# Gate weights prepared inside the projection loop instead of ahead of it

## What was changed

The loads of wg and wo are issued later, behind Wq and the next x group. The gate's preparation is cut into four parts (gate_part) that TensorE runs at the end of steps 0 to 3 of the first loop, each behind xg_read, since they share the bank pS[1] with x_logits; the VectorE and ScalarE pieces between them move into steps 1 to 4, and x_logits of steps 1 to 4 waits for them. The bias of the logits gets a product of its own in step 3. The wide copies of the two biases move to another tile. Besides, the logits of a batch wait for their own sum (lgx_set) instead of the later one, and in the experts ScalarE no longer waits for idx_ready ahead of the first three scalings.

```diff
...
         P = [sb(f"P{i}", [128, 3, 4 * LQ]) for i in range(2)]
         P += [room[:, i * 12 * LQ:(i + 1) * 12 * LQ].rearrange("p (c n) -> p c n", c=3) for i in range(2)]
         woT = P[0][:].rearrange("p c n -> p (c n)")[:, 0:2 * D].rearrange("p (k n) -> p k n", k=2)
-        mean_of, xgT, bo_wide = P[1][:, 0, 0:128], P[1][:, 0, 128:128 + LQ], P[0][:, 1, 64:64 + 2 * LQ].rearrange("p (k n) -> p k n", k=2)
-        bv_wide = P[0][:, 2, 0:2 * LQ].rearrange("p (k n) -> p k n", k=2)
+        mean_of, xgT, bo_wide = P[1][:, 0, 0:128], P[1][:, 0, 128:128 + LQ], P[1][:, 1, 0:2 * LQ].rearrange("p (k n) -> p k n", k=2)
+        bv_wide = P[1][:, 2, 0:2 * LQ].rearrange("p (k n) -> p k n", k=2)
         O = sb("O", [128, 4 * LQ])
         nm = sb("nm", [LQ, H])
         mm_wide = sb("mm", [LQ, 128], BF16)
...
                 sp.dma_start(q_of(b, slice(ROWS, ROWS + 2), slice(0, H)), mT[:]).then_inc(mrow_loaded[b % 2], 16)
 
             x_group(0)
-            sp.wait_ge(mean_set, 1)
-            sp.dma_start(wg[:, :, 0:NE], w.Wg.rearrange("(k p) n -> p k n", p=128)).then_inc(wg_loaded, 16)
-            sp.dma_start(wo[:, :, 0:D], w.Wo.rearrange("(k p) n -> p k n", p=128)).then_inc(wo_loaded, 16)
             sp.dma_start(wq_raw[:], w.Wq.rearrange("(k p) n -> p k n", p=128)).then_inc(wq_loaded, 16)
             x_group(1)
+            sp.wait_ge(wg_padded, 1)
+            sp.dma_start(wg[:, :, 0:NE], w.Wg.rearrange("(k p) n -> p k n", p=128)).then_inc(wg_loaded, 16)
             sp.dma_start(wk_raw[:], w.Wk).then_inc(wk_loaded, 16)
             context(0)
             x_group(2)
+            sp.dma_start(wo[:, :, 0:D], w.Wo.rearrange("(k p) n -> p k n", p=128)).then_inc(wo_loaded, 16)
             context(1)
             x_group(3)
             sp.dma_start(wv[:], w.Wv).then_inc(wv_loaded, 16)
...
             root(0)
             act.wait_ge(bq_loaded, 16)
             act.activation(bq[:], bq_raw[:], ACT.Copy, scale=float(DK) ** -0.5).then_inc(bq_ready, 1)
-            act.wait_ge(gate_made, 2)
-            act.activation(woT.rearrange("p k n -> p (k n)"), pS[0][:], ACT.Copy).then_inc(wot_copied, 1)
             root(1)
             act.wait_ge(bq_ready, 1)
             for j in range(G):
...
                 if live_q(j + 2):
                     root(j + 2)
                 q_piece(j, 0, 1)
+                if j == 2:
+                    act.wait_ge(wot_ready, 1)
+                    act.activation(woT.rearrange("p k n -> p (k n)"), pS[1][:], ACT.Copy).then_inc(wot_copied, 1)
                 x_logits_copy(j)
                 q_piece(j, 1, 0)
                 if kb is not None:
...
                 dve.wait_ge(xb_ready, b + 1)
                 dve.wait_ge(wo_ready, b + 1)
                 if b == 0:
-                    dve.wait_ge(scaled, 4)
+                    dve.wait_ge(xg_biased, 1)
                 wait(dve, lg_done, b - 1)
-                dve.tensor_tensor(lgx[p][:], pM[0][0:LQ, D:DX], xg[:, b, :], ALU.add)
+                dve.tensor_tensor(lgx[p][:], pM[0][0:LQ, D:DX], xg[:, b, :], ALU.add).then_inc(lgx_set, 1)
                 dve.tensor_tensor(xo[:], pM[0][0:LQ, 0:D], xb[p][:], ALU.add).then_inc(x1_ready, 1)
 
             def x1_statistics(b):
...
             x_scale(0)
             for b in range(4):
                 x_norm(0, b)
-            dve.wait_ge(gate_made, 1)
-            dve.tensor_tensor(wgc[:], wg[:, :, 0:NE], pS[1][:, 256:256 + NE].unsqueeze(1).to_broadcast([128, 2, NE]), ALU.subtract)\
-               .then_inc(gate_kept, 1)
             x_statistics(1)
             x_copies(dve, 0)
-            dve.wait_ge(gate_made, 3)
-            dve.tensor_copy(wo[:, :, D:DX], pS[1][:, 256:256 + 2 * NE].rearrange("p (k e) -> p k e", k=2)).then_inc(gate_kept, 1)
             x_scale(1)
             for j in range(G):
                 def maxima(h0, h1):
...
                 maxima(0, 2)
                 if live_q(j + 2):
                     x_scale(j + 2)
+                if j == 1:
+                    dve.wait_ge(wg_mean, 1)
+                    dve.tensor_tensor(wgc[:], wg[:, :, 0:NE], pS[1][:, 256:256 + NE].unsqueeze(1).to_broadcast([128, 2, NE]),
+                                      ALU.subtract).then_inc(wgc_ready, 1)
+                if j == 3:
+                    dve.wait_ge(wog_ready, 1)
+                    dve.tensor_copy(wo[:, :, D:DX], pS[1][:, 256:256 + 2 * NE].rearrange("p (k e) -> p k e", k=2)).then_inc(wog_copied, 1)
+                if j == 4:
+                    dve.wait_ge(bog_ready, 1)
+                    dve.tensor_copy(bo[:, D:DX], pS[1][0:LQ, 256:256 + NE]).then_inc(bog_copied, 1)
                 maxima(2, 5)
                 if j + 1 < DVE_COPIES:
                     x_copies(dve, j + 1)
...
                     k_third(j - 1, 1)
                 if j == 0:
                     dve.wait_ge(bo_ready, 1)
-                    dve.tensor_copy(bo[:, D:DX], pK[0:LQ, D:DX]).then_inc(gate_kept, 1)
                     dve.tensor_tensor(bo[:, 0:D], pK[0:LQ, 0:D], bo[:, 0:D], ALU.add).then_inc(bo_done, 1)
             for m in range(FIRST, LAST):
                 if live(m + 2, 1):
...
                 pool.memset(kst[i][ROWS:ROWS + 2].bitcast(I32), 0x3F803F80).then_inc(ones_set, 1)
                 pool.wait_ge(ones_set, i + 1)
 
-            pool.memset(wg[:, :, NE:32], 0.0).then_inc(mean_set, 1)
+            pool.memset(wg[:, :, NE:32], 0.0).then_inc(wg_padded, 1)
             marks = ((T.ident, 1.0), (T.identb, 1.0), (negb, -1.0))
             for t, _ in marks:
                 pool.memset(t[:], 0.0).then_inc(zeroed, 1)
...
                 pool.tensor_scalar(y[:], yy[:], 1.5, y[:], ALU.add, ALU.mult).then_inc(root_set, 1)
 
             def logits(b):
-                pool.wait_ge(x1_ready, b + 1)
+                pool.wait_ge(lgx_set, b + 1)
                 pool.wait_ge(root_set, 5 * b + 5)
                 pool.tensor_scalar(T.lg[:, b * NE:(b + 1) * NE], lgx[b % 2][:], y[:], None, ALU.mult).then_inc(lg_done, 1)
 
...
 
             pool.wait_ge(gx_ready, 1)
             pool.wait_ge(bo_done, 1)
-            pool.wait_ge(gate_kept, 3)
+            pool.wait_ge(bog_copied, 1)
             pool.tensor_scalar(bo[:], bo[:], gx[0:LQ], None, ALU.mult).then_inc(scaled, 1)
             pool.tensor_scalar(wo[:], wo[:], gx[:], None, ALU.mult).then_inc(scaled, 1)
             pool.memset(mhalf[:], -0.5).then_inc(scaled, 1)
             pool.wait_ge(scaled, 3)
             pool.wait_ge(xg_read, G)
-            pool.tensor_tensor(xg[:], xg[:], bo[:, D:DX].unsqueeze(1).to_broadcast([LQ, B, NE]), ALU.add).then_inc(scaled, 1)
+            pool.tensor_tensor(xg[:], xg[:], bo[:, D:DX].unsqueeze(1).to_broadcast([LQ, B, NE]), ALU.add).then_inc(xg_biased, 1)
             for m in range(FIRST, LAST):
                 if live(m + 5, EARLY_K):
                     k_low_part(m + 5, 0)
...
 
             def x_logits(g):
                 if g == 0:
-                    pe.wait_ge(gate_kept, 2)
+                    pe.wait_ge(wg_loaded, 16)
+                if g == 1:
+                    pe.wait_ge(wgc_ready, 1)
+                if g == 2:
+                    pe.wait_ge(wot_copied, 1)
+                if g == 3:
+                    pe.wait_ge(wog_copied, 1)
+                if g == 4:
+                    pe.wait_ge(bog_copied, 1)
                 if g == EARLY_K + 1:
                     pe.wait_ge(k_cut[0], 3 * EARLY_K)
                 wait(pe, xg_read, g)
...
             def x_logits_back(g):
                 pe.wait_ge(xg_copied, g + 1)
                 pe.transpose(x_bank(g)[0:LQ, 128:256], xgT, T.ident[:]).then_inc(xgt_ready, 1)
+
+            def gate_part(j):
+                if j in (0, 1, 2, 3):
+                    pe.wait_ge(xg_read, j + 1)
+                if j == 0:
+                    pe.wait_ge(mean_set, 1)
+                    for k in range(2):
+                        last = pe.matmul(pS[1][:, 256:256 + NE], mean_of, wg[:, k, 0:NE], start=(k == 0), stop=(k == 1))
+                    last.then_inc(wg_mean, 1)
+                if j == 1:
+                    pe.wait_ge(wo_loaded, 16)
+                    for k in range(2):
+                        for r in range(2):
+                            last = pe.transpose(pS[1][:, r * D + k * 128:r * D + (k + 1) * 128], wo[:, k, r * 128:(r + 1) * 128],
+                                                T.ident[:])
+                    last.then_inc(wot_ready, 1)
+                if j == 2:
+                    for k in range(2):
+                        for r in range(2):
+                            last = pe.matmul(pS[1][:, 256 + k * NE:256 + (k + 1) * NE], woT[:, r, k * 128:(k + 1) * 128], wgc[:, r, :],
+                                             start=(r == 0), stop=(r == 1))
+                    last.then_inc(wog_ready, 1)
+                if j == 3:
+                    pe.wait_ge(bv_ready, 2)
+                    for i, (lhs, rhs) in enumerate([(bv_wide[:, k, :], wo[:, k, D:DX]) for k in range(2)] +
```

(38 more changed lines are left out.)

## What the kernel has to compute

```python
x = x + tanh(g_xattn[0]) * xattn(layernorm(x), ctx, ctx, Wq, bq, Wk, bk, Wv, bv, Wo, bo)   # x (32, 112, 256), ctx (32, 375, 128), 16 heads of 16
...
# in the feed-forward part, on layernorm(x), 3584 tokens:
S = sigmoid(xt @ Wg).T                     # Wg (256, 8)
G, I = top_k(S, n * C / e)                 # 896 tokens for each expert
out = (gelu(xt[I] @ W1 + b1) @ W2 + b2) * G[..., None]
x = x + tanh(g_ffn[0]) * zeros.at[I].add(out)
```

## Baseline

| | |
|---|---|
| median of 3 runs | 874.76 us (872.03 to 875.47) |
| the profiled execution | 872.03 us, span 870.3 us |
| TensorE matmul busy | 792.3 us, 91% |
| VectorE busy | 648.0 us, 74% |
| ScalarE busy | 566.1 us, 65% |
| GpSimd busy | 409.7 us, 47% |
| mean granted TensorE clock | 0.962 |

### Profiler output for the unedited kernel

One profiled execution on the slowest core, in us unless ns is written; L12 is line 12 of the kernel. 1 busy time (PEld: TensorE's weight loads), 2 busy tenths in 40 slices (PEclk: granted clock), 3 DMA queues, 4 the chain that ended last, 5 costly groups with the idle time before them and its releaser, 6 DMA issues. The chain is left out here.

```text
span 870.3 us, 22199 instructions
## 1 busy us (share of the span) xinstructions
PE 792.3 (91%) x8300; PEld 652.8 (75%) x8300; DVE 648.0 (74%) x1600; ACT 566.1 (65%) x1196; POOL 409.7 (47%) x531
## 2 busy tenths in 40 slices
PE   6989999999999999999982039999999999999995
PEld 4545888888888888888771027889888888888894
DVE  6778888888889888898844867787676676765542
ACT  2655888887888788888770127575758483939470
POOL 4672344445444455444435411664656575653504
PEclk9999999999999999999996559999999999999998
DMA  7753567776667777776313003253443535252303
GB/s 169 197 127 77 143 163 175 182 181 170 168 167 188 176 174 170 167 184 165 88 45 120 0 18 133 61 150 61 123 95 95 124 73 141 61 138 51 43 2 42
DMA packets 96483, 104.63 MB, mean 120 GB/s; under 512 B 12016, under 2 KB 92544, under 8 KB 96384
## 3 DMA queue, kind: packets, MB, share of 16 engines
q1 hardware_dynamic: 84128, 88.50, 40.3%
q0 software_dynamic: 10752, 14.69, 9.8%
q10 hardware_dynamic: 1504, 0.12, 0.2%
HBM read 39.60 MB, written 14.68 MB: 62 GB/s over the span
## 5 line engine op out<-in xcount | busy, mean ns | idle before, releaser
L504 DVE TENSOR_REDUCE a_nm<-a_pS 112x1 f32<-112x375 f32 x350 | 181.4, 540 | 33.6 <-PE a_pS L840 28.8
L1827 PE MATMUL e_p<-w2hl,e_hh 128*128 128x512 f32 x440 | 156.9, 397 | 0.0
L1620 POOL DMA_INDIRECT out_dram<-e_y,e_idx x56 | 89.1, 1591 | 111.3 <-ACT e_y L1659 100.6
L831 PEld LDWEIGHTS a_pT<-a_qst,a_kst 98*128 98x128 bf16 x1536 | 112.9, 98 | 38.2 <-issue 6.5
L831 PE MATMUL a_pT<-a_qst,a_kst 98*128 98x112 bf16 x1536 | 138.0, 212 | 1.7 <-ACT a_room L322 1.1
L713 POOL TENSOR_TENSOR a_kp<-a_k_rest,a_kp 128x375 bf16<-128x375 f32 x56 | 50.8, 910 | 170.3 <-ACT a_kp L342 170.3
L1829 PE MATMUL e_p<-w2hl,e_hl 128*128 128x256 f32 x440 | 122.8, 279 | 0.0
L840 PE MATMUL a_pS<-a_kst,a_qst 96*112 96x375 bf16 x350 | 111.8, 329 | 1.9 <-DVE a_nm L504 1.7
L1707 DVE TENSOR_TENSOR e_hl<-e_hid,e_hh 128x384 fp32r<-128x384 f32 (+1 forms) x128 | 77.8, 623 | 47.7 <-ACT e_hh L1652 38.8
L322 ACT ACTIVATE a_P<-a_pT 128x448 f32<-128x448 f32 x192 | 97.0, 541 | 23.8 <-PE a_pT L831 23.6
L322 ACT ACTIVATE a_room<-a_pT 128x448 f32<-128x448 f32 x192 | 100.0, 539 | 10.5 <-PE a_pT L831 10.4
(11 more groups left out here) (275 smaller groups left out, 1684.2 us busy)
## 6 DMA issues: line engine op xcount, KB each, us to landing
a_kst<-a_kp SPq DMA_DIRECT2D x192, 192.0 KB, 3.5
w<-in_L_ffn_W_dram SPq DMA_DIRECT2D x16, 1024.0 KB
a_qst<-a_qp SPq DMA_DIRECT2D x96, 112.0 KB, 3.5
a_craw<-in_ctx_dram SPq DMA_DIRECT2D x32, 128.0 KB
a_room<-in_x_dram SPq DMA_DIRECT2D x8, 448.0 KB, 6.1
a_xb<-in_x_dram SPq DMA_DIRECT2D x32, 112.0 KB, 2.9
out_dram<-a_x SPq DMA_DIRECT2D x32, 112.0 KB, 2.1
xn_scratch<-a_x SPq DMA_DIRECT2D x32, 112.0 KB, 2.2
```

Of the source, the lines that this page charges most:

```text
L504: dve.tensor_reduce(nm[:, h:h + 1], s_bank(b, h)[0:LQ, 0:LK], AXX, ALU.max, negate=True).then_inc(s_used, 1)
L831: last = pe.matmul(pT[u % 2][:, j * LQ:(j + 1) * LQ], kst[b % 4][:, h, c * 128:(c + 1) * 128], q_of(b, slice(None), h), start=True, stop=True)
L1620: pool.indirect_dma_start(out=out, out_offset=bass.IndirectOffsetOnAxis(ap=idx[r % 2][:, g:g + 1], axis=0), in_=y[g][:], in_offset=None, c ...
L1827: pe.matmul(p2[g % 2][:], hh[:, f, rows], T.w2hl[r % 2][:, f].rearrange("p q d -> p (q d)"), start=(f == 0), stop=(f == 7), skip_group_che ...
```

## On the chip

The kernel now needs 0.54% more time.

The change made the kernel slower: 879.60 us median (877.28 to 880.84, 8 runs) against 874.81 us for the kernel before in the same runs, a ratio of 1.0054 (95% interval 1.0041 to 1.0067), which is 4.7 us. The prediction had 880.8 us in a range of 875.5 to 884.5.

The account below looks back on a forecast made before the run. TensorE, in program order and hardly idle in the first 55 us, was taken as the bound; -1.1 + 4.1 + 4.1 gave +7, less one for slack, so 6 us: 880.8 us, between 875.5 and 884.5.

Parts of the forecast that it names:

- up to the first projection of step 1: Start of the kernel: Wq there about 1.1 us sooner, and the first transposes and projection with it; -1.1 us.
- parts in steps 1 to 3: idle time and products: First loop, TensorE: 0.55 us waiting for xg_read, then 0.5 to 0.9 us of products, in three steps; about +4.1 us.
- slack: Taken off the sum of the terms, place not named: some slack may take up one microsecond, +7 becoming 6 us.
- waits of x_logits: First loop, four steps: x_logits waits for late VectorE pieces or ScalarE's woT copy; 1.3, 1.4, 0.7, 0.7 us, +4.1 us.
- The head: Before the loop: Wq load about 1.1 us sooner; taking the gate products (1.74 us for eight) out gives next to nothing.
- The part with the mean: First loop, the step with the mean: products taken out of the bo sum pay for the part; no net cost.
- The other parts: Three steps, between a step's last product and the next projection: 0.55 us waiting, then 0.5 to 0.9 us of products.
- The place of the loop: The change acts in the first 55 us, where eight x groups are projected, a step taking about 8 us.
- The rest of the diff: Removed idx_ready wait and earlier logits: off the path, no time given.

## Review

### Why the prediction was right

The main cause of the measured 4.7 us (1.0054, interval 1.0041 to 1.0067) is that TensorE runs its queue in order and nearly without gaps in steps 1 to 4 of the first loop, and that the gate's preparation was put into that queue: with the four parts and all that waits for them left out, the kernel took 872.90 us, 2.0 us under the one before, instead of 879.60 us. In the timelines the stretch from the first projection of step 1 to that of step 5 is 33.59 us before, 39.84 after and 33.58 without the parts.

The Trainium skill, in the page "PSUM — Partial Sum Buffer", section "Engine vs sequencer instructions", says that matmuls start and complete in program order. The trace agrees: the projection of step 2 began at 29.68 us before, and in after it stood behind the four transposes of Wo, ahead of which TensorE had been idle for 0.79 us, and began at 30.82.

The terms, in us, by the ratios of the runs and by the timelines of before and after. Each ratio has an interval of about 1.1 us to either side; the timeline column is of single executions.

| term | forecast | by the ratios | in the timelines |
|---|---|---|---|
| up to the first projection of step 1 | -1.1 | -2.0, without the parts | -0.71 |
| parts in steps 1 to 3: idle time and products | +4.1 | | +4.04 |
| slack | -1 | | -0.77 |
| parts less slack | +3.1 | +4.0, with the first part | +3.27 |
| waits of x_logits | +4.1 | +2.7 | +2.98 |
| sum | +6.1, taken as +6 | +4.7 | +5.54 by the start of step 5 |

The timelines divide each step at three starts. From x_logits to the next step's projection steps 1 to 3 took 3.90, 3.91 and 3.90 us before, and 5.01, 5.42 and 5.32 after: +4.04; step 4, which has no part at its end, took 5.93 in both. From the second projection of a step to x_logits, steps 1 to 4 took 1.60, 1.59, 1.60 and 1.60, and then 2.26, 2.88, 2.12 and 2.11: +2.98. From the first projection to the second they took 2.14, 2.48, 2.47 and 2.47, and then 2.22, 2.14, 2.22 and 2.21: -0.77.

- **The head.** It was said that Wq would be there about 1.1 us sooner, and the first transposes and projection with it, and that taking the gate's products out of the head gives next to nothing. The direction and the path were right, and so was the second point: the first projection began 0.76 us after VectorE's copy of the transposed x both before (12.70 and 13.46) and after (11.38 and 12.14). The size is not settled. By the timelines the first projection came 1.32 us sooner, but 0.71 us were left at step 1. The run without the parts gained 2.0 us (1.0 to 3.1), in part since step 0 has two bias products fewer, and putting the old order of the loads back cost 1.7 us over after (881.59 us). With one order of the loads, VectorE started on Wq at 7.94 us in one execution and at 8.69 in another, so one trace cannot size this term.
- **The part with the mean.** It was said that the products taken out of the bias sum pay for it. They did: from x_logits of step 0 to the projection of step 1 it is 3.90 us before, 3.72 after and 3.36 without the parts.
- **The other parts.** It was said that each would first wait for xg, 0.55 us, and then take 0.5 to 0.9 us. The idle time is 0.79 us in each of the three, of which 0.17 to 0.18 us had been there ahead of the projection, so 0.61 more; the projection began another 0.49, 0.91 and 0.81 us behind the start of the part. Both sizes were right. With the parts moved behind the projection, so that neither the wait for xg nor that of x_logits is left, the kernel took 874.52 us, the time of the one before. Of the 4.0 us that the parts cost by the ratios, 1.9 are their place (1.67 in the timelines) and 2.1 the products (1.97). The 1.67 is 36.86 us for the stretch with the copies early less 35.55 with the parts behind the projection, and 0.36 (3.72 less 3.36) for the first part, which lies ahead of that stretch where it stands at the end of step 0.
- **The waits of x_logits.** The mechanism was right, including that ScalarE's copy comes behind its q_piece, and the size of the term was the miss: 4.1 us forecast, 2.7 us measured when the copies were put early (876.58 us). The four waits were forecast as 1.3, 1.4, 0.7 and 0.7 us and are 0.60, 1.21, 0.45 and 0.44; for the first of them the forecast's own reading of the rows had given 1.1, not 1.3. In step 1 VectorE's last x_scale operation had moved forward by 1.27 us, from 26.79 to 25.52, and TensorE by less (its wait began at 25.21, where x_logits had started at 25.78). In step 3 the last x_scale operation had begun 0.71 us after x_logits (42.44 and 41.73); in after it began only 0.15 us behind TensorE's arrival (45.30 and 45.15).
- **Slack.** One microsecond was taken off for slack in the loop, without saying where it lies, so that its size fits is partly luck. The timelines show 0.77 us of it, inside the projection: where its first product starts without a wait, as it does behind a part, the second follows 2.14 to 2.22 us later, and 2.47 to 2.48 us where VectorE's wait of 0.17 to 0.18 us comes first. Before, in step 2:

```profile
29.68 1.77 PE L783 MATMUL a_pO<-a_xnT,a_wq 128*128 128x448 f32 x4 [0.18 <-DVE a_qp L498]
...
32.16 1.67 PE L783 MATMUL a_pM<-a_xnT,a_wq 128*128 128x448 f32 x4
```

  In after the two begin at 30.82 and 32.96. What makes the longer gap was not tried.
- **The clock.** It was not in the forecast, and it is not the cause. TensorE waits about 2.2 us ahead of step 5 in every version. In the profile of before the projection behind it ran in 1.74 us, and with the copies early too; in after it took 3.33 us, without the parts 3.32, with the parts behind the projection 3.22, and with the old loads 2.45, at a granted clock of 0.50 to 0.64 in the slowest stretch of each (1.00 is 2.4 GHz), that is partly or wholly at 1.2 GHz. So the two profiles put 1.6 us of the clock into their difference of 6.5 us. But the 5.54 us are there before that projection starts, and the kernels do not differ in the clock: the mean granted clock, averaged over the executions on record, is 0.962 for the kernel before (29), 0.962 for after (13) and 0.961 without the parts (12). Among the executions with 0.963 or 0.964, the kernel before took 871.90 to 874.93 us (12) and after 877.28 to 879.17 us (4).
- **The place of the loop.** The forecast had all eight x groups in the first 55 us, where step 5 has yet to begin (55.63); the change acts in steps 0 to 4, so the sum is not touched.
- **The rest of the diff** (the logits that wait for their own sum, and the removed wait for idx_ready) was called off the path. It was not tried alone. Without the parts both are still in place, and that kernel's stretch of steps 1 to 5 and its time leave no loss for them; a small gain of theirs would hide in the -2.0.

### What to carry to other kernels

Ahead of the loop, where TensorE waited for the first x group anyway, the gate's products were nearly free; moved into a loop where its queue has no gap, they cost their own time, and also every wait at the place where they are put. Here products of about 3.2 us cost 2.1 us, their place in the queue 1.9 us, and the late copies that the next matmul waited for 2.7 us. When work has to go into such a queue, put it behind something that is ready anyway, and put what hands its result on first in the other engines' lists; here the two together gave 4.6 us back. Judge the order of the loads apart from that of the work: with the old order put back the kernel took 1.7 us longer, so the loads of this change were a gain, and the place of the work hid it.

### What the runs showed of the hardware

- After the same wait of 2.2 us ahead of step 5, the granted clock fell in four of six profiles and stayed at 1.00 in two. The fall shows in the windows view of the kernel without parts, and in that of before, over the same microseconds, it does not:

```profile
52.00:56.00 4.00, 1.79 (x4) 0.84 (x3) 3.93 (x15) 0.22 (x1) 3.52 (x2) 0.71 0.94 192
56.00:60.00 4.00, 4.00 (x10) 2.60 (x9) 1.26 (x3) 0.63 (x1) 0.00 (x0) 0.50 0.20 52
```

```profile
52.00:56.00 4.00, 1.53 (x8) 0.70 (x6) 4.00 (x10) 1.29 (x3) 3.94 (x3) 1.00 1.12 215
56.00:60.00 4.00, 4.00 (x15) 2.13 (x14) 2.96 (x14) 1.38 (x4) 0.83 (x1) 1.00 0.42 94
```

  From the first projection of step 5 to the second it was 2.77 us before (55.63 to 58.40) and 5.45 us without the parts (54.38 to 59.83), so the fall cost up to 2.7 us. The Trainium skill, in "TensorE: Matmul & The Clock Gate", section "What's actually happening", has the same two levels, 1.2 and 2.4 GHz, and the profiles agree (0.50 and 1.00). It also says that at the start of a kernel the number of slow matmuls differs from run to run of the same kernel; for the start of the kernel no run here shows that. That one kernel meets the lower clock to different extents is seen in its executions: the mean granted clock of the 29 of the kernel before goes from 0.957 (877.21 us) to 0.964 (872.97 to 874.93 us). Why the same wait ends in either is open.
- At the start of the kernel the granted clock reads 1.00, yet the first projection takes 3.24 to 3.33 us where later ones take 1.67 to 1.77. The head's 1.32 us at the first projection had shrunk to 0.53 us by x_logits of step 0 (18.14 before, 17.61 after), since the second projection took 2.41 us in after and 1.67 us before. With the old order of the loads put back, which starts the first projection at 14.12 us, the second took 3.18 us. So the first matmuls of the kernel are slow for some microseconds, an earlier start loses a part of its gain to them, and the granted clock of that stretch does not show it.
